# One weight load of a two-layer decoder issued in eight parts

**Profile.** How to read it: one execution, slowest core, us unless ns; L and a number is a source line. 1 busy time by engine, 2 the same in 40 slices (tenths; PEclk the granted TensorE clock), 3 DMA queues, 4 the chain that set the end, 5 groups by cost and what they waited for, 6 DMA issues and landing times.

```text
span 249.9 us, 6074 instructions; the slowest of 8 cores (246.2 to 249.9 us)
## 1 busy us (share of the span) xinstructions
PE 227.0 (91%) x2291; PEld 179.9 (72%) x2291; DVE 171.6 (69%) x477; ACT 98.5 (39%) x228; POOL 71.3 (29%) x120
## 2 busy tenths in 40 slices
PE   6599998999977799999999989898979799999994
PEld 2486587899765577788796545677766399999993
DVE  2479593254779985246975877969746468998776
ACT  2425651421356877863222555543521032221220
POOL 2839969600164000020304333744310100000000
PEclk9869999999999999999999999999979999999999
DMA  7499920000000073000000026867860004960000
GB/s 164 132 295 263 328 83 0 3 1 3 0 0 3 2 278 130 5 3 0 3 1 0 0 90 229 258 197 267 272 218 3 0 0 124 295 217 0 1 4 21
DMA packets 6877, 24.31 MB, mean 97 GB/s; under 512 B 1344, under 2 KB 1600, under 8 KB 6336
## 3 DMA queue, kind: packets, MB, share of 16 engines
q1 hardware_dynamic: 6560, 22.43, 28.3%
q10 hardware_dynamic: 288, 1.49, 2.4%
HBM read 23.70 MB, written 0.13 MB: 95 GB/s over the span
## 4 chain that ended last, share of the span: by engine, by line
PE 71%; DVE 10%; DMA 5%; POOL 5%; ACT 4%; issue 4%; SPq 0%; POOLq 0%; ACTq 0%; DVEq 0%
PE psum L810 66%; DVE area L1587 4%; DMA w_w_in<-in_w_in_dram 4%; PE psum L963 2%; DMA area<-area 1%; ACT area L727 1%; DVE H L1879 1%; DVE area L1747 1%; PE psum L829 1%; ACT area L637 1%; POOL area L1964 1%; POOL area L1976 1%; POOL area L2010 1%; POOL area L2008 1%; POOL area L1981 1%
## 5 line engine op out<-in xcount | busy, mean ns | idle before, releaser
L810 PE MATMUL psum<-area 128*64 128x65 f32 (+7 forms) x1264 | 94.5, 263 | 3.3 <-ACT area L596 1.1
L810 PEld LDWEIGHTS psum<-area 128*64 128x64 f32 (+5 forms) x1264 | 79.3, 142 | 16.5 <-issue 4.9
L1916 POOL TENSOR_TENSOR small_work<-small_work,pw 128x1 f32<-128x1 f32 (+1 forms) x16 | 9.2, 577 | 86.7 <-DVE small_work L1365 82.5
L810 PE MATMUL psum<-identb 128*128 128x512 bf16 x69 | 20.5, 419 | 3.8 <-POOL identb L2139 2.0
L786 ACT ACTIVATE area<-psum 128x128 f32<-128x128 f32 x34 | 9.4, 277 | 33.4 <-PE psum L810 32.4
L1587 DVE TENSOR_REDUCE area<-psum 128x2 f32<-128x512 f32 x32 | 19.7, 677 | 1.5 <-PE psum L810 1.5
L637 ACT ACTIVATE area<-psum 128x512 f32<-128x512 f32 x32 | 17.6, 596 | 3.8 <-PE psum L810 3.7
L727 ACT ACTIVATE area<-psum 128x512 f32<-128x512 f32 x24 | 12.6, 598 | 11.3 <-PE psum L810 11.3
L1879 DVE SCALAR_TENSOR_TENSOR H<-psum,area,H 128x256 f32<-128x256 f32 x32 | 15.5, 484 | 1.3 <-DVE area L1873 0.2
L1747 DVE TENSOR_REDUCE area<-psum 128x2 f32<-128x512 f32 x24 | 15.0, 682 | 1.7 <-PE psum L810 1.7
L810 PE MATMUL psum<-AT,w_mamba 128*128 128x128 f32 x128 | 15.6, 278 | 0.3 <-ACT AT L496 0.3
(11 more groups left out here) (283 smaller groups left out, 368.0 us busy)
## 6 DMA issues: line engine op xcount, KB each, us to landing
area<-in_experts_dram SPq DMA_DIRECT2D x31, 384.0 KB, 4.6
w_mamba<-in_mamba_dram SPq DMA_DIRECT2D x1, 2816.0 KB, 14.9
w_mamba<-in_mom_dram SPq DMA_DIRECT2D x1, 2440.0 KB, 9.5
w_fexp<-in_fexp_dram SPq DMA_DIRECT2D x1, 2056.0 KB, 22.4
w_w_in<-in_w_in_dram ACTq DMA_DIRECT2D x1, 1288.0 KB, 9.1
w_w_in<-in_experts_dram SPq DMA_DIRECT2D x3, 384.0 KB, 5.4
w_ctx<-in_ctx_dram SPq DMA_DIRECT2D x1, 512.0 KB, 4.7
w_rot<-in_rot_dram SPq DMA_DIRECT2D x1, 512.0 KB, 16.9
```

The source lines that it names most:

```text
L810: return nc.tensor.matmul(out, lhsT, rhs, start=first, stop=last)
```

**Timings so far.**

- median time: 252.06 us
- time of the profiled execution: 251.61 us
- its span, slowest core: 249.9 us
- spans of the eight cores: 246.2 to 249.9 us
- TensorE busy: 227.0 us (91%)
- VectorE busy: 171.6 us (69%)
- ScalarE busy: 98.5 us (39%)
- chain that ended last: TensorE, VectorE, DMA: 71%, 10%, 5%
- read from HBM: 23.70 MB
- packets of SyncE's queue: 6560 for 22.43 MB

**Reference program.**

```
x = x + mamba(layernorm(x))              # state space mixer and gated MLP
x = x + cross_attn(layernorm(x), ctx)    # 32 heads of 8, axial rotary
x = x + low_rank_experts(layernorm(x))   # 8 experts, top 2
x = x + mixture_attn(layernorm(x))       # the mixture attention, below
x = x + feature_attn(layernorm(x), ctx)
x = x + moe(layernorm(x))                # 32 experts, top 8, and shared ones
```

```
q = x @ Wq;  k = x @ Wk;  v = x @ Wv;  g = x @ Wg
logits = einsum('hbtd,dn->hbtn', q, Wgate)
qe = einsum('hbtd,hde->hbte', q, Wq_exp);  ke = einsum('hbtd,hde->hbte', k, Wk_exp)
# softmax attention per head and per kept memory, weighted, times silu(g)
return o.reshape(b, t, VAL_DIM) @ Wo
```

**Patch.** The load is issued as eight transfers, each an eighth of the columns of all 128 partitions, on the same queue and at the same place. Each adds 16 to the same semaphore, and the one wait for it counts to eight times 16.

```diff
+MOM_LOADS = 8
...
             sp.wait_ge(*K.ready("tensor", ("down", NT - 1)))
-            sp.dma_start(packs["mom"][:, 0:size_of["mom"]], io["mom"]).then_inc(loaded["mom"], 16)
+            for n in range(MOM_LOADS):
+                part = slice(size_of["mom"] * n // MOM_LOADS, size_of["mom"] * (n + 1) // MOM_LOADS)
+                sp.dma_start(packs["mom"][:, part], io["mom"][:, part]).then_inc(loaded["mom"], 16)
             maxima_rows(1)
...
-                pe.wait_ge(loaded["mom"], 16)
+                pe.wait_ge(loaded["mom"], 16 * MOM_LOADS)
                 projected(ps, w_aq, 0)
```

**Outcome.** Slower: a run takes 1.4% more time than it did.

The changed kernel takes 255.76 us, median of four runs (254.44 to 257.6). The kernel before took 251.62 us (four runs, 250.54 to 255.9). The ratio is 1.0142, with a 95% interval from 1.0086 to 1.0198: slower by 1.4%, some 3.6 us. Medians here are of all executions and ratios only of those in which neither half of the chip was slowed by a lower clock, so the two can differ by up to half a per cent. The profiled execution took 255.31 us. Its slowest core spans 253.6 us, against 249.9 before; the eight cores span 247.7 to 253.6 us.

The account below looks back on a forecast made before the run. The prediction took TensorE to bound the kernel, with nothing on its chain waiting for this load. Its terms summed to 0 us on the chain, at most 1 us either way, giving 252.1 us, within 250.4 to 253.9.

Parts of the forecast that it names:

- The slack of 32 us: Weight load on the SyncE queue: lands near 97.6 us, first read at 129.39, so some microseconds' shift moves nothing by itself.
- The later issue of the copies: SyncE queue, tile 1 row copies: seven more issues move two by about 2.3 us, two by about 1, four not.
- 4 us of slack: First scores of tile 1: start no earlier than about 98.45 us, 4 us after the moved row copies.
- the sum is 0 us on the chain, with at most 1 us: TensorE's chain: the change adds 0 us, at most 1 us either way from where the row copies land.
- the bytes and the bandwidth in use stay: The load's transfer: still 2440 KB in 9.5 us after the split.
- the case that copies queue behind the load: Tile 1 row copies: if they queue behind the load's data, they land after 97.6 us either way.
- The slower case that was named: Load pieces don't overlap, 3.2 us each; load lands at 113.7, tile 1 scores wait some 15 us, about 267 us; slower chance 0.04.

**Why the prediction was wrong.**

**What costs the time.** The prediction was 252.1 us, within 250.4 to 253.9, from no change on the chain; the kernel took 255.76 us, 1.4% more than before (1.0% when it was run again). Splitting the load into eight transfers makes it land later, 11.8 us after its first issue in place of 10.2 (means of eight cores). The row copies with the negated maxima of tile 1 stand behind it in the same queue and land with it, and TensorE waits for them before the first scores of tile 1: 1.06 to 2.66 us on all eight cores, against 0.30 to 1.25 us on four cores before. With the split load issued behind these copies there is no such wait, and the ratio to the kernel before is 0.997.

**The slack of 32 us.** The prediction said that the load itself has 32 us until its first use. That held: it still lands by 101.2 us in the profiled execution, and even issued 13 us later, behind the row copies, it landed by 114.3 us, ahead of its first use near 129.

**The later issue of the copies.** The prediction moved the first pair of copies by 2.3 us and said that this alone costs nothing. Issue moved by 2.0 us (mean), and the claim held: with the copies alone made 2.7 us later by a wait, the ratio was 0.998. Its reason, 4 us of slack, did not: the copies cost nothing by being late because they land with the load, however late they are issued within these limits.

**The step that failed: "the sum is 0 us on the chain, with at most 1 us".** It had two parts. First, the term that was put at nothing, since "the bytes and the bandwidth in use stay": the landing was taken to be 97.6 us either way. The bytes did stay, but the load landed 1.7 us later, and seven more transfers in the queue cost about 0.2 us each: seven transfers of only 1 KB behind the single load took its landing from 10.2 to 11.7 us and the time to 1.010 of the kernel before. The shorter pieces alone, as one transfer, added 0.7 us and no measurable time. Second, "4 us after the moved copies", the slack of the scores that need these copies, was counted from the copies' issue. The prediction itself named the case that copies queue behind the load, and in that case the slack runs from the landing: on the slowest core before, the copies landed at 98.07 us and their scores began near 98.4. With some 0.4 us of slack a landing 1.7 us later is a wait, more than the "at most 1 us" that the prediction allowed.

**The term that was missing.** After waits of 1.92 to 2.66 us TensorE's granted clock fell to 0.50, which is 1.2 GHz of 2.4, on three of the eight cores, for some 3 us. On the slowest core that added 1.3 us to a wait of 1.92 us, so its loss was 3.2 us at this place, of the 3.7 us by which its span is longer than that of the slowest core before (253.6 against 249.9). Both of these cores have one more such fall later, near 184 and 188 us, which is no part of the difference.

**The slower case that was named.** The prediction's way to slower was the right path, copies behind a longer load, but sized at 15 us from transfers that don't overlap at all. They do overlap; what stays between them is small. A load that much longer did show in another shape: with eight transfers of 16 partitions each it took 23.6 us, TensorE waited 12.94 us, and the kernel took 267.0 us. That the prediction gave 267 us for its case too is chance, for here it is the packets that took longer, 2.6 us in place of 0.74.

**What stays open.** What the 0.2 us of a small transfer consist of was not tested; its packets of 64 and 4 B took 0.01 us each. The effects of more transfers and of short pieces, 1.5 and 0.7 us by themselves, stand beside 1.7 us in the change (2.1 us when it was run again), and beside 0.7 us for eight transfers in place of one when nothing urgent stands behind them. Each is a difference of means of one profiled execution, in which the cores differ by 1.1 to 2.9 us, so they don't show whether the two effects add up. Not explained are also some gaps of TensorE that end before the load and the copies concerned have landed: 1.63 us on one core with the copies made late, and 0.5 to 1.05 us on three cores with the single load behind the copies, all while the load was under way.

**What to carry to other kernels.**

Small transfers that were issued behind a large one in the same queue landed when it did, so their slack is to be read from the landing of what stands ahead of them, not from their own issue. Before splitting a load, look at what is queued behind it: here each further transfer pushed that back by about 0.2 us. If a load has tens of microseconds to spare, the place to try for it is behind the small transfers that have none; here splitting it cost nothing there (ratio 0.997 with eight transfers, 1.001 with one).

**What was not expected of the hardware.**

Eight transfers of 16 partitions each moved the same 128 packets of 19.5 KB at 2.6 us each, against 0.74 us in one transfer of 128 partitions, and the load took 23.6 us in place of 10.2. "DMA: Bandwidth & Descriptors" of the Trainium skill (Rules for kernel authors) says that two transfers to disjoint halves of the partitions serialize, and advises one 128-partition transfer. This run agrees with the advice, and here each packet itself took 3.5 times as long.

A wait of TensorE of 2.27 us left the granted clock at 1.00 on one core of the changed kernel, and waits of 1.92, 2.08 and 2.66 us were followed by 0.50 on three others. When the kernel was run again, 2.27 us were followed by 0.50, and so were 1.38 us on another core, while 1.68 us were not. So the length of a wait alone did not tell whether the clock fell, and the fall made a wait of 1.92 us cost 3.2.
